# ScalarE's order in an edge loop: the silu between the row scalings of the group before

## The edit

ScalarE's program in the loop was, per group c: silu(c), scalings of its first pair, scalings of its second pair (in the very first group the silu stood last). Now the silu of group c + 1 stands between the scalings of the first and the second pair of group c; the very first silu stands ahead of everything, and the last iteration is written out so that no silu of a group beyond the end is asked for. The waits of each instruction, its operands and the programs of the other engines are the same.

```diff
--- before.py
+++ after.py
@@ -558,21 +558,21 @@
                     return y_sb[:, i * BODY + T, k:k + 1]
                 return y_flat[:, bass.ds((i * BODY + T) * 4 + k, 1)]
 
-            def body(i):
+            def body(i, last=False):
+                if isinstance(i, int) and i == 0:
+                    silu(i, 0)
                 for c in range(4):
-                    first = isinstance(i, int) and c == 0
-                    if not first:
-                        silu(i, c)
-                    for q in (2 * c, 2 * c + 1):
-                        scaled_rows(i, q)
-                    if first:
-                        silu(i, c)
+                    scaled_rows(i, 2 * c)
+                    if not (last and c == 3):
+                        silu(*at_group(i, c + 1))
+                    scaled_rows(i, 2 * c + 1)
 
             act.wait_ge(y_in, 16)
             with act.If(fl == 0):
                 body(0)
-                with act.Fori(1, ITERS) as i:
+                with act.Fori(1, ITERS - 1) as i:
                     body(i)
+                body(ITERS - 1, last=True)
             with act.Else():
                 def one_tile(t):
                     act.wait_ge(g_hid, t + 1)
@@ -833,6 +833,11 @@
     return (i - 1, q + 8) if q < 0 else (i, q)
 
 
+def at_group(i, c):
+
+    return (i + 1, 0) if c == 4 else (i, c)
+
+
```

## What the kernel has to compute

```python
h = jax.nn.silu(edge_length_embedded @ W_mlp1 / math.sqrt(N_BASIS))
ew = h @ W_mlp2 / math.sqrt(N_HID)
wa, wb, wc, wd = ...                      # 64 columns each
g0 = f0[edge_src]
g1 = f1[edge_src]
y0 = edge_attr[:, 0]
y1 = edge_attr[:, 1:4]
m0a = wa * g0 * y0[:, None]
m0b = wb * jnp.einsum('eum,em->eu', g1, y1) / math.sqrt(3.0)
m1a = wc[:, :, None] * g0[:, :, None] * y1[:, None, :]
m1b = wd[:, :, None] * g1 * y0[:, None, None]
s_mid = jax.ops.segment_sum(jnp.concatenate([m0a, m0b], axis=1), edge_dst, num_segments=N)
v_mid = jax.ops.segment_sum(jnp.concatenate([m1a, m1b], axis=1), edge_dst, num_segments=N)
```

## The kernel as it stood

| what | value |
|---|---|
| median of 3 runs | 680.5 us |
| the profiled execution: its own time / its span | 683.16 us / 681.4 us |
| busy, share of the span: TensorE matmul, VectorE, GpSimd, ScalarE | 90%, 76%, 67%, 61% |
| granted TensorE clock from 200 to 600 us | 1.00 |
| first scalings of the loop on ScalarE | 112.00 us |
| first hidden matmuls, first silu | 115.73 us, 116.51 us |
| last gather starts, last product is added | 645.03 us, 654.7 us |

### Its profile

The page is one execution under the profiler, slowest core; times in us unless marked ns, Lnnn a source line. Parts: engine busy times, 40 slices in busy tenths (PEclk is TensorE's granted clock), DMA queues, the critical chain, the costliest instruction groups (busy, mean ns, idle before and its releaser), DMA issues.

```text
span 681.4 us, 17838 instructions
## 1 busy us (share of the span) xinstructions
PE 613.4 (90%) x4320; PEld 556.9 (82%) x4320; DVE 518.9 (76%) x1829; ACT 417.6 (61%) x1410; POOL 454.7 (67%) x437
## 2 busy tenths in 40 slices
PE   1999199999999999999999999999999999999998
PEld 0899098988988887888888788888888888888888
DVE  7840977887878778787878787787888788787835
ACT  2200085776777777777777777776777777777700
POOL 3840904777777777777777777777777777777700
PEclk9755589998999999999999999999999999999989
DMA  9430035444434434434444344344444344344345
GB/s 325 169 127 1 0 104 177 129 116 123 121 114 120 126 111 122 122 112 122 115 121 122 115 121 124 111 122 122 119 122 119 115 128 122 111 122 113 102 106 189
DMA packets 39574, 83.12 MB, mean 122 GB/s; under 512 B 10198, under 2 KB 20282, under 8 KB 39042
## 3 DMA queue, kind: packets, MB, share of 16 engines
q0 software_dynamic: 19968, 54.55, 28.1%
q1 hardware_dynamic: 18768, 26.87, 12.1%
q10 hardware_dynamic: 818, 1.46, 0.8%
HBM read 71.44 MB, written 9.75 MB: 119 GB/s over the span
## 4 chain that ended last, share of the span: by engine, by line
PE 21%; DMA 20%; DVE 18%; POOL 17%; issue 16%; DVEq 3%; ACT 3%; ACTq 1%; POOLq 0%
DMA arena<-table,src_i 19%; POOL arena L311 17%; PE bank L376 7%; PE bank L433 5%; DVE arena L761 4%; PE bank L418 3%; ACT arena L543 3%; DVE normed L642 2%; DVE arena L615 2%; DVE room L751 2%; PE bank L360 2%; PE bank L489 2%; PE bank L482 2%; DVE sel L701 2%; DVE sel L694 1%
## 5 line engine op out<-in xcount | busy, mean ns | idle before, releaser
L311 POOL DMA_INDIRECT arena<-table,src_i x416 | 410.4, 987 | 151.1 <-issue 109.7
L543 ACT ACTIVATE arena<-arena,y_sb 128x64 f32<-128x64 f32 x1248 | 341.6, 337 | 155.3 <-DMA arena<-table,src_i 153.4
L433 PEld LDWEIGHTS bank<-sel,room 128*128 128x128 f32 x2496 | 313.1, 193 | 12.6 <-DVE room L751 1.8
L433 PE MATMUL bank<-sel,room 128*128 128x96 f32 x2496 | 308.6, 273 | 1.6 <-DVE room L751 1.6
L418 PE MATMUL bank<-w,room 100*128 100x256 f32 x832 | 226.5, 395 | 31.8 <-ACT room L537 30.7
L418 PEld LDWEIGHTS bank<-w,room 100*128 100x128 f32 x832 | 143.0, 190 | 72.9 <-DVE room L751 30.3
L737 DVE TENSOR_TENSOR arena<-arena 128x128 f32<-128x128 f32 x208 | 61.1, 294 | 93.3 <-ACT arena L543 67.0
L747 DVE TENSOR_TENSOR room<-bank,arena 128x384 f32<-128x384 f32 x208 | 114.9, 552 | 0.0
L761 DVE TENSOR_TENSOR arena<-arena,bank 128x96 f32 x416 | 103.0, 248 | 9.3 <-PE bank L433 8.1
L740 DVE TENSOR_TENSOR room<-bank,arena 128x256 f32<-128x256 f32 x208 | 86.9, 418 | 0.0
L537 ACT ACTIVATE room<-bank 100x512 f32<-100x512 f32 x104 | 60.0, 577 | 0.0
(11 more groups left out here) (75 smaller groups left out, 245.3 us busy)
## 6 DMA issues: line engine op xcount, KB each, us to landing
el<-el_parts SPq DMA_DIRECT2D x156, 60.0 KB
arena<-table,src_i POOLq DMA_INDIRECT x416, 2.7
x_sb<-in_x SPq DMA_DIRECT2D x5, 640.0 KB, 11.1
out_nodes<-room SPq DMA_DIRECT2D x25, 128.0 KB, 1.8
el_parts<-el_bits SPq DMA_DIRECT2D x3, 1040.0 KB, 4.5
room<-in_el SPq DMA_DIRECT2D x1, 2080.0 KB, 8.7
table<-arena SPq DMA_DIRECT2D x2, 768.0 KB, 3.9
table<-arena SPq DMA_DIRECT2D x1, 896.0 KB, 4.1
```

The source lines that it names most:

```text
L311: nc.gpsimd.indirect_dma_start(g_rows[:, t % SLOTS, :], None, table[:, :], bass.IndirectOffsetOnAxis(src_i[:, t:t + 1], 0)).then_inc(gathe ...
L433: last = nc.tensor.matmul(msg_ps[q % 2][:, tt, g:g + SELS, :], pr[:, block * MUL:block * MUL + P], s, start=True, stop=True)
L543: last = nc.scalar.activation(out[:, m, :], g_rows[:, slot, (1 + m) * MUL:(2 + m) * MUL], ACT.Copy, scale=y(1 + m))
```

## Forecast, written ahead of the run

The prediction took the loop to be bound by GpSimd's gathers, 416 times about 535 us. With 0 us in the loop and 0 at its end, perhaps 0.2 us either way, it forecast 680.5 us, range 679.4 to 681.8 us.

## Timing with the edit

| | kernel before | changed kernel |
|---|---|---|
| median (executions) | 679.48 us (20) | 681.54 us (20) |
| lowest to highest | 675.76 to 681.35 us | 678.59 to 686.40 us |
| the profiled execution, its span | 683.16 us, 681.4 us | 681.59 us, 679.8 us |

What follows compares the result with a forecast made beforehand.

Steps and rivals of the forecast that it cites:

- The gathers bind the loop, and no gap ahead of them is over 0.3 us: Loop, 124 to 645 us: GpSimd's 416 gathers take about 535 us, no gap over 0.3 us; the change removes nothing.
- The silu's earlier place clears TensorE's waits: Loop: moving 104 silus earlier should clear most of TensorE's 29.9 us of waits for the silu, without reaching the gathers.
- 14 us of slack between ScalarE's order and GpSimd: Loop and its start: a slot is asked for again after 20.6 us, products are done after 6.4 us; 0 us.
- Behind the last gather the order is that of before, so 0 us: End of the loop: landing, scaling, products, messages, additions as before, with no silu among them; 0 us.
- The rival that was named: Loop: ScalarE stands at a silu while gathered rows lie ready; 0.1 us per group, 691 us; slower by over 0.2%: 0.07.

## Review

### Why the prediction was wrong

The prediction said that nothing changes, 680.5 us with a range of 679.4 to 681.8 us. The changed kernel took 681.54 us. That lies in the range only because the kernel before, beside it, stood at 679.48 us: the ratio is 1.004 (1.0022 to 1.0059), and slower by over 0.2% had been given a chance of 0.07. A repetition gave 1.0018 (0.9999 to 1.0038), and over all executions whose clock is listed the means lie 1.65 us apart.

**The main cause.** Behind the loop TensorE's granted clock falls from 2.4 to 1.2 GHz (1.00 to 0.50) more often and for longer than before. No longer held up by the silu, TensorE has finished all that it can do when the last gathers land. In the two traces of the changed kernel it then idles twice (0.85 and 1.71 us, 0.81 and 1.72 us) instead of once (1.64 and 1.65 us), and what follows, part of the last messages (the matmuls that sum the products by destination) and the first matmuls of the output projection, runs at half the clock. From the start of the last 12 matmuls of the messages to the end the kernels took 28.2 us where the clock stayed up (a trace of the kernel before), 29.8 us with a fall of 3.4 us (both traces of the changed kernel and the other one of the kernel before), and 31.4 us with a fall of 6.8 us (with the silu one pair earlier still). So the fall of 3.4 us costs 1.65 us, and the longer one 3.2 us.

How often it falls is read from the mean granted clock that each execution lists. Of those in which the clock stood at half for 61 to 65 us ahead of the loop, a mean of 0.951 or less shows a further fall: 16 of 52 in the kernel before, 18 of 25 in the changed one. By these means (twice the missing share of the clock, times the span) it stood at 0.50 for 65.28 us in the average execution of the kernel before and for 68.04 us in that of the changed one. If all of the 2.76 us more lies behind the loop, it costs 2.76 x 1.65 / 3.4 = 1.3 us; that is an estimate, and most of the 1.65 us between the kernels (by chance the same number as the cost of one fall). Six filler matmuls that keep TensorE busy through the idle stretches took the fall away, with no such mean in 22 executions, and the changed kernel then stood at 0.9998 (0.9977 to 1.0019) of the kernel before.

What exactly makes the clock fall is not isolated. It fell in every trace with two idle stretches behind the loop (four, of three kernels), but also in one of three with one.

The Trainium skill (TensorE: Matmul & The Clock Gate, "What's actually happening") calls the throttled clock the default state, which activity releases. The traces agree in part: the clock stood at 0.50 behind two idle stretches, and at 1.00 where filler took their place, but a single idle stretch of 1.65 us left it at 1.00 in one trace of the kernel before.

**Point by point.**

- "The gathers bind the loop, and no gap ahead of them is over 0.3 us": right, before and after.
- "The silu's earlier place clears TensorE's waits": right; 29.9 us of waits for the silu became 0.5 us. TensorE's waits ahead of the messages, for VectorE's products, grew from 1.6 us to 29.6 us instead.
- "14 us of slack between ScalarE's order and GpSimd": right as far as the slots of gathered rows go. It overlooked that a gather's own duration depends on VectorE. One that starts 0.03 to 0.12 us behind the start of VectorE's wide multiply of the selection matrices (384 elements, 0.55 us) takes 1.3 instead of 0.95 us; 34 to 40 of 416 are hit in the traces of the two kernels. With that multiply left out of the loop the old order took 668.51 instead of 679.94 us. The change acts on this too. Selections that VectorE starts late, of which 14 of 23 missed the gather, fell from 10 and 13 of 50 in two traces to 1 and 3. But the count of slowed gathers, 40 and 34 before, 38 and 39 after (33 and 44 in the two orders with filler), doesn't show a difference that so few traces could establish.
- "Behind the last gather the order is that of before, so 0 us": this is the step that failed. The order and the work were the same, but not TensorE's state on arrival: how long it had idled, and so its clock. The prediction put this part at 0 us, and the whole sum at 0.2 us either way; measured were 1.65 us more in each trace of the two kernels with a fall.

The rival that was named, ScalarE waiting at a silu until the slack is used up, did not occur: the longest gap ahead of a gather stayed 0.3 us.

What stays open: how the 1.65 us divide. The clock is shown to fall more often, and a fall of 3.4 us to cost 1.65 us; its share of 1.3 us is an estimate. A part by more slowed gathers is neither shown nor excluded: 36 on the mean of three traces in the old order, 40 of three in the new one, would make over 1 us at 0.35 us each, but the counts of one order alone differ by 7. Nor does the filler decide it. The two orders with filler lie 0.7 us apart in the mean (683.10 us for the new one, 682.42 us for the old one, standard error 0.6 us), although in the old order the filler itself held the last messages back by 0.8 us. The profiled pair alone would have given the wrong sign, since the trace of the kernel before happened to have both the fall and 40 slowed gathers.

The Trainium skill (SBUF — State Buffer, "Who interferes with whom") says that a VectorE instruction with two SBUF inputs contends with a GpSimd instruction that reads SBUF, and that the port pair that they share is an exclusive lock. The traces agree for an indirect gather, which reads its indices from SBUF: it ended 1.37 us behind the start of the multiply, whenever it started in the 0.03 to 0.42 us behind that. A gather that started less than 0.03 us behind was not held up.

### What to carry to other kernels

Where one engine sets the pace and another is given slack, ask what the second does with it at the end of the stage: a TensorE that is done early idles, and the next stage may start at half the clock. Six filler matmuls kept it up here, but in the order in which TensorE was less idle they also delayed its real work by 0.8 us. A fixed cadence isn't fixed if the pacing instruction shares anything with an engine whose phase you move; look at the spread of its durations, not at the mean alone. For effects of a few tenths of a per cent compare many executions, and sort them by their granted clock, before a single pair of traces is believed.

### What was not expected of the hardware

- A VectorE multiply of 384 elements with both inputs in SBUF (0.55 us) delays an indirect gather that starts 0.03 us or more behind its own start by up to 0.39 us, but not one that starts ahead of it by 0.2 us or more; leaving it out, 50 instructions, took 11.4 to 12.5 us off the kernel.
- A delay of this kind feeds back: the gathers set VectorE's phase, so the multiply came 0.03 to 0.12 us ahead of a gather again and again, in 34 to 40 of 50 selections of the two kernels. That the gathers set the phase is inferred from this regularity; no run shows it by itself.
- The clock at 0.50 from about 25 to 90 us cost nothing that can be seen above the spread: executions of the kernel before without that fall took 677.6 to 685.4 us, those with it 675.8 to 686.4 us. The fall of 3.4 us at the end cost 1.65 us, since TensorE is on the path there.
- The clock fell behind the loop though TensorE had never idled longer than 1.64 to 1.96 us there, and with one idle stretch of 1.65 us it fell in one trace and not in another.
